# Routing of a mixture of experts shared between VectorE and ScalarE, its bias products placed behind the row list, and gathers issued ahead of scatters

## The diff under test

The schedule routes a group one step earlier and puts a single turn of all combine weights, and all b2 products, behind the row list; blocks of products of zeros (3, 4, 2 and 5 of them) stand between the last steps of TensorE. The gate product takes plain fp32 operands in place of three split terms. ScalarE makes the multiplied one-hots, as Relu(token - token * |count - block|). GpSimd issues the gather of tile j+3 ahead of the scatter of tile j-2, splits w2 of three experts in halves behind the second normalization's statistics, and one more expert's earlier. Loads of the second and third u tile wait for the gathered rows of the tile before. Tiles in SBUF are placed anew. Cut to its core:

```diff
-WARM = (4, 2, 1, 1)
+WARM = (4, 2, 1, 1, 3, 4, 2, 5)
...
-        if 0 <= s - 9 - 6 < BATCH:
-            got += [("gate", s - 9 - 6)]
         if 0 <= s - 9 - 5 < BATCH:
-            got += [("lo", (1, s - 9 - 5))]
+            got += [("gate", s - 9 - 5)]
...
+        if s == 12:
+            got += [("expert_weights", 1)]
         for g, (lo, hi) in enumerate(GROUPS):
+            if s == hi - 1 + 14:
+                got += [("route", g)]
+            if s == BATCH + 14 and g == len(GROUPS) - 1:
+                got += [("warm", 3)]
             if s == hi - 1 + 15:
-                got += [("route", g)]
+                got += [("pos", u) for u in range(lo, hi)] + [("slots", g), ("blocks", g)]
             if s == hi - 1 + 16:
-                got += [("pos", u) for u in range(lo, hi)] + [("slots", g)] + [("turn", u) for u in range(lo, hi)]
-            if s == hi - 1 + 17:
-                got += [("inv", u) for u in range(lo, hi)] + [("b2", u) for u in range(lo, hi)]
-        if s == BATCH + 16:
-            got += [("places", 0)]
+                if hi == BATCH:
+                    got += [("warm", 4)]
+                got += [("inv", u) for u in range(lo, hi)]
+        if s == BATCH + 15:
+            got += [("warm", 5), ("places", 0), ("turn", 0)] + [("b2", u) for k in range(2) for u in range(k, BATCH, 2)]
+            got += [("warm", 6)]
...
+                elif j < U_SLOTS:
+                    sp.wait_ge(rows_landed[j - 1], 32)
...
-            store_combine(0)
-            for u in range(*GROUPS[0]):
-                store_acc(u)
-            store_combine(1)
-            store_combine(2)
-            for u in range(GROUPS[0][1], BATCH):
-                store_acc(u)
+            for g in range(len(GROUPS)):
+                store_combine(g)
...
             load_up(0)
+            for k in range(2):
+                for u in range(k, BATCH, 2):
+                    store_acc(u)
...
+                    if ln and u >= 2:
+                        half_down(D_EARLY + u // 2, u % 2)
...
-                    for n in range(1, D_EARLY):
+                    for n in ((1, 2), (D_EARLY,))[i]:
                         split_down(n)
...
-            split_down(D_EARLY)
-            split_down(D_EARLY + 1)
...
             for j in range(Z_SLOTS):
                 gather_rows(j)
-            for j in range(NT):
-                if D_EARLY + 2 + j < E:
-                    split_down(D_EARLY + 2 + j)
+            split_down(E - 1)
+            for j in range(NT + 2):
                 if j + Z_SLOTS < NT:
                     gather_rows(j + Z_SLOTS)
-                add_rows(j)
+                if j >= 2:
+                    add_rows(j - 2)
...
+                elif step == "blocks":
...
+                            nc.scalar.activation(in_block[:, t % (TT // 2), r], count_sb[:], ACT.Abs,
+                                                 bias=parts_f[:, 1, t, r:r + 1]).then_inc(block_far, 1)
...
+                            nc.scalar.activation(in_block[:, t % (TT // 2), r], in_block[:, t % (TT // 2), r], ACT.Relu,
+                                                 scale=number("minus_token")[:, t:t + 1],
+                                                 bias=number("token")[:, t:t + 1]).then_inc(in_block_done, 1)
...
-                            nc.vector.tensor_scalar(in_block[:, t % (TT // 2), r], count_sb[:], parts_f[:, 1, t, r:r + 1],
-                                                    number("token")[:, t:t + 1], ALU.is_equal, ALU.mult).then_inc(in_lane_done, 1)
...
-                        w = gate_hl[:].rearrange("p k s e -> p k (s e)")
-                        ins = split_sum(ps[:, k * 2 * E:(k + 1) * 2 * E],
-                                        ((z_hi[:, t, 0:P], w[:, 0]), (z_lo[:, t], w[:, 0]), (z_hi[:, t, P:], w[:, 1])))
+                        mm(dst, z[:, 0:P], gate_raw[:, 0], start=True, stop=False)
+                        ins = mm(dst, z[CB:P, P:2 * P], gate_raw[CB:P, 1], start=False, stop=True)
...
-                    for k in range(2):
-                        ins = mm(ps[0:E, k * P:(k + 1) * P], combine[:, 2 * i + k], ident[:], start=True, stop=True)
-                    ins.then_inc(filled, 1)
+                    nc.tensor.transpose(ps[:, 0:P], combine[:].rearrange("p t e -> p (t e)"), ident[:]).then_inc(filled, 1)
...
+                    rows = slice(32 * (i // 2), 32 * (i // 2) + 32)
+                    for k in range(2):
+                        ins = mm(ps[:, k * C:(k + 1) * C], combine_t[rows], b2_sb[rows, 2 * (i % 2) + k],
                                  start=True, stop=True)
```

More of the change, by code:

```diff
@@ L53, in number_columns @@
     out, at = {}, 0
-    for name, n in (("token", TT), ("base", E), ("pair", 2), ("limit", E), ("one_more", E), ("mine", E), ("block", 1),
+    for name, n in (("token", TT), ("minus_token", TT), ("base", E), ("pair", 2), ("limit", E), ("one_more", E), ("mine", E), ("block", 1),
                     ("row", 1), ("tile", NT), ("half", NH), ("pad", NH)):
@@ L162, in conv_attn_moe_kernel @@
 def conv_attn_moe_kernel(nc, x_rows, x_tok, w_qkv0, wc_t, gamma, w_kqv, b_kq, b_v, w_feat, proj_t, proj_b, gate_w,
-                         gate_b, w1, b1, w2, b2, eye, heads, batches, lower, before, count_up, numbers, out):
+                         gate_b, w1, b1, w2, b2_by_block, eye, heads, batches, lower, before, count_up, numbers, out):
     order = schedule()
@@ L212, in conv_attn_moe_kernel @@
         gate_raw = own.tile("gate_raw", [2, E])
-        gate_hl = own.tile("gate_hl", [2, 2, E], F32R)
         gate_b_sb = own.tile("gate_b_sb", [E])
@@ L217, in conv_attn_moe_kernel @@
         gate_stat = own.tile("gate_stat", [4, TT])
-        beats = own.tile("beats", [TT, E, E], BF16)
-        ties = own.tile("ties", [TT, E, E], BF16)
+        beats = own.tile("beats", [TT // 2, E, E], BF16)
+        ties = own.tile("ties", [TT // 2, E, E], BF16)
         rank = own.tile("rank", [TT, E])
@@ L247, in conv_attn_moe_kernel @@
         gate_of = own.tile("gate_of", [8])
-        combine_t = own.tile("combine_t", [2, 2 * P])
-        b2_sb = own.tile("b2_sb", [C])
+        combine_t = own.tile("combine_t", [P])
+        b2_sb = own.tile("b2_sb", [4, C])
         w2_raw = own.tile("w2_raw", [2, KT * C])
@@ L269, in conv_attn_moe_kernel @@
         den = first.tile("den", [2, 2 * H])
-        kq_at = first.at
-        kq = first.tile("kq", [2, 6, CH])
-        v_aug = first.tile("v_aug", [TT, H, AUG])
+        y_at = first.at
         kv_a = first.tile("kv_a", [BATCH, HA * AUG])
@@ L276, in conv_attn_moe_kernel @@
         y_t = first.tile("y_t", [2, 2, 2 * P])
-        split = Region(kq_at, first.at)
+        kq_at = first.at
+        kq = first.tile("kq", [2, 6, CH])
+        v_aug = first.tile("v_aug", [TT, H, AUG])
+        split = Region(y_at, first.at)
         w1_raw = [split.tile(f"w1_raw{k}", [2 * F]) for k in range(2)]
@@ L282, in conv_attn_moe_kernel @@
         kqv_raw = split.tile("kqv_raw", [2, 3 * C])
+        d_at = kq_at
         conv = Region(first.at, end_at)
@@ L287, in conv_attn_moe_kernel @@
         xb = conv.tile("xb", [HH, BATCH * WW])
+        w0a = conv.tile("w0a", [3 * CK])
+        w0b = conv.tile("w0b", [3 * CK])
+        conv.at = max(conv.at, d_at + 4 * 2 * KT * C * (E - D_EARLY + 1))
         q0 = conv.tile("q0", [BATCH, HH, CK])
@@ L297, in conv_attn_moe_kernel @@
         attn_t = conv.tile("attn_t", [T])
-        w0a = conv.tile("w0a", [3 * CK])
-        w0b = conv.tile("w0b", [3 * CK])
         wc_sb = conv.tile("wc_sb", [C])
@@ L302, in conv_attn_moe_kernel @@
         gamma_sb = conv.tile("gamma_sb", [1])
-        ring_at = first.at + 4 * 2 * KT * C * D_EARLY
-        d_all = Region(ring_at - 4 * 2 * KT * C * E, ring_at).tile("d_all", [E, KT * 2 * C], F32R)
+        ring_at = kq_at + 4 * 2 * KT * C * E
+        assert first.at <= ring_at - 4 * 2 * KT * C * D_EARLY
+        d_all = Region(kq_at, ring_at).tile("d_all", [E, KT * 2 * C], F32R)
         second = Region(ring_at, end_at)
@@ L310, in conv_attn_moe_kernel @@
         kp = second.tile("kp", [TT, C])
-        after = Region(second.at, end_at)
-        later = Region(kq_at, ring_at - 4 * 2 * KT * C * E)
+        later = Region(y_at, kq_at)
         y_out = later.tile("y_out", [4, C])
@@ L317, in conv_attn_moe_kernel @@
         u_ring = [ring.tile(f"u_ring{k}", [UROW], F32R) for k in range(U_SLOTS)]
+        z_t = Region(z_at, own.at).tile("z_t", [TT, 2 * P])
         over_z = Region(z_at, own.at)
@@ L323, in conv_attn_moe_kernel @@
         rows_in = [over_kqv.tile(f"rows_in{k}", [2, ROW]) for k in range(Z_SLOTS)]
-        gz_hi = [after.tile(f"gz_hi{k}", [2, 2, P], F32R) for k in range(2)]
-        gz_lo = [after.tile(f"gz_lo{k}", [2, 2, P], F32R) for k in range(2)]
+        gz_hi = [later.tile(f"gz_hi{k}", [2, 2, P], F32R) for k in range(2)]
+        gz_lo = [later.tile(f"gz_lo{k}", [2, 2, P], F32R) for k in range(2)]
         sums = Region(ring_at, second.at)
@@ L405, in conv_attn_moe_kernel @@
```

(73 more changed lines are left out.)

28 lines of the change are left out of this document (9 added, 19 removed).

## The computation

```python
logits = x_flat @ gate_w + gate_b
gates = softmax(logits)
topk_gates, topk_idx = top_k(gates, 2)
topk_gates = topk_gates / (sum(topk_gates) + 1e-09)
combine = sum(topk_gates[:, :, None] * one_hot(topk_idx, E), axis=1)
for e in range(E):
    h = gelu(x_flat @ w1[e] + b1[e])
    y = h @ w2[e] + b2[e]
    out = out + combine[:, e:e + 1] * y
```

## Baseline

| | before |
|---|---|
| median of 3 runs | 487.81 us (485.32 to 492.3) |
| profiled execution, its time | 491.85 us |
| profiled execution, its span | 490.0 us |
| PE, DVE, ACT, POOL busy | 397.8, 255.0, 208.4, 232.2 us |
| granted clock, mean | 0.858 |

### One profiled run, no edit

One profiled execution on the slowest core, in us unless ns is written; L12 is line 12 of the kernel. 1 busy time (PEld: TensorE's weight loads), 2 busy tenths in 40 slices (PEclk: granted clock), 3 DMA queues, 4 the chain that ended last, 5 costly groups with the idle time before them and its releaser, 6 DMA issues.

```text
span 490.0 us, 7127 instructions
## 1 busy us (share of the span) xinstructions
PE 397.8 (81%) x2382; PEld 329.4 (67%) x2382; DVE 255.0 (52%) x628; ACT 208.4 (43%) x522; POOL 232.2 (47%) x200
## 2 busy tenths in 40 slices
PE   8977997999999996366420797989898999998915
PEld 5744454687676775253220697889897989998914
DVE  0178887794432678978730356544535344443400
ACT  1024562534242122000000585577767585875604
POOL 0287789444400214500025138876767576774430
PEclk8567999989999999575555698999999999998966
DMA  7998895000300022311165254777777577773146
GB/s 150 234 343 293 306 305 210 2 1 1 97 1 0 23 64 67 114 34 40 33 225 211 72 162 135 200 216 226 188 227 185 164 221 205 214 243 56 19 75 212
DMA packets 35867, 70.76 MB, mean 144 GB/s; under 512 B 10328, under 2 KB 27320, under 8 KB 31864
## 3 DMA queue, kind: packets, MB, share of 16 engines
q1 hardware_dynamic: 26136, 56.03, 34.3%
q0 software_dynamic: 9696, 14.28, 14.4%
HBM read 50.54 MB, written 19.76 MB: 143 GB/s over the span
## 4 chain that ended last, share of the span: by engine, by line
PE 36%; DVE 17%; DMA 14%; ACT 8%; issue 7%; POOL 7%; ACTq 0%; POOLq 0%; SPq 0%; DVEq 0%
PE bank L1142 8%; DMA rows_in<-z_dram,token_rows 8%; DMA acc_dram<-y_out,token_rows 5%; POOL acc_dram L712 4%; PE bank L1415 3%; ACT h_f L836 3%; ACT h_hi L835 3%; DVE scores_e L918 3%; PE bank L1370 2%; PE bank L1199 2%; POOL rows_in L701 2%; PE bank L1314 2%; PE bank L1285 2%; PE bank L1416 1%; DVE in_block L1060 1%
## 5 line engine op out<-in xcount | busy, mean ns | idle before, releaser
L712 POOL DMA_INDIRECT acc_dram<-y_out,token_rows x46 | 73.6, 1600 | 60.5 <-DVE y_out L1121 50.5
L1113 DVE TENSOR_TENSOR h_lo<-h_f,h_hi 128x512 fp32r<-128x512 f32 x69 | 54.3, 790 | 84.3 <-ACT h_f L836 84.3
L1142 PE MATMUL bank<-gz_hi,u_ring 128*128 128x256 f32 x414 | 88.0, 293 | 7.9 <-DVE gz_lo L1095 4.2
L701 POOL DMA_INDIRECT rows_in<-z_dram,token_rows x46 | 52.6, 1145 | 69.7 <-DVE token_rows L1086 50.4
L1415 PE MATMUL bank<-d_all,h_hi 128*128 x276 | 84.9, 373 | 0.1
L835 ACT ACTIVATE h_hi<-bank,u_ring 128x256 fp32r<-128x256 f32 x138 | 69.2, 501 | 27.6 <-PE bank L1142 27.6
L1142 PEld LDWEIGHTS bank<-gz_hi,u_ring 128*128 128x128 f32 x414 | 72.4, 200 | 9.0 <-issue 8.8
L1142 PE MATMUL bank<-gz_lo,u_ring 128*128 128x256 f32 x276 | 75.4, 290 | 0.0
L1416 PE MATMUL bank<-d_all,h_lo 128*128 x276 | 70.4, 255 | 0.0
L836 ACT ACTIVATE h_f<-bank,u_ring 128x256 f32<-128x256 f32 x138 | 70.0, 507 | 0.0
L1142 PEld LDWEIGHTS bank<-gz_lo,u_ring 128*128 128x128 f32 x276 | 55.3, 200 | 0.0
(11 more groups left out here) (194 smaller groups left out, 792.2 us busy)
## 6 DMA issues: line engine op xcount, KB each, us to landing
u_ring<-u_dram SPq DMA_DIRECT2D x23, 1155.0 KB, 5.5
u_dram<-u_split SPq DMA_DIRECT2D x8, 1155.0 KB, 5.2
w_raw<-in_w_dram SPq DMA_DIRECT2D x8, 768.0 KB, 6.6
w_raw<-in_w_dram POOLq DMA_DIRECT2D x6, 576.0 KB, 4.1
t_tok<-in_x_tok_dram SPq DMA_DIRECT2D x1, 1536.0 KB, 9.3
z_dram<-z_tok SPq DMA_DIRECT2D x8, 192.0 KB, 2.0
acc_dram<-t_tok SPq DMA_DIRECT2D x8, 192.0 KB, 2.2
t_tok<-acc_dram SPq DMA_DIRECT2D x8, 192.0 KB, 4.2
```

What stands on the lines that cost most here:

```text
L701: nc.gpsimd.indirect_dma_start(rows_in[slot][:, k], None, z_dram, bass.IndirectOffsetOnAxis(ap=token_rows[:, h:h + 1], axis=0)).then_inc(r ...
L712: nc.gpsimd.indirect_dma_start(acc_dram, bass.IndirectOffsetOnAxis(ap=token_rows[:, h:h + 1], axis=0), y_out[:, h % 4], None, compute_op=A ...
L1113: nc.vector.tensor_tensor(h_lo[j % 2][:, two], h_f[:, q % 3], h_hi[j % 2][:, two].bitcast(F32), ALU.subtract).then_inc(h_done, 1)
L1142: ins = mm(dst, a, b, start=(k == 0), stop=(k == len(terms) - 1))
```

## Expected

Between about 190 and 268 us serial routing on VectorE was taken to bound the kernel, then TensorE the expert loop. 12.9 + 5 + 4 + 3 - 5 + 8 = about 28 us less gave 460 us, range 448 to 472 us.

## Timing with the edit

Slower: a run takes 0.72% more time than it did.

The changed kernel takes 492.74 us in the median of 20 runs (490.06 to 496.4), the one before 489.43 us (485.32 to 494.42, 20 runs): a ratio of 1.0072, interval 1.0047 to 1.0097. It is slower by under one per cent, where 28 us less were forecast.

A forecast was written before the change was run, and what follows sets the result against it.

The forecast's parts named there:

- the smaller gate product and the missing low parts: In the serial routing stretch, a smaller gate product and no low parts were to give about 3 us.
- ScalarE's share of the one-hots: In the routing, multiplied one-hots costing VectorE 9.8 us go to ScalarE in two passes; counted as 5 us won.
- The b2 blocks and the comparisons: In the routing, b2 products and additions leave the wait chain, 12.9 us; first-group comparisons without GpSimd's splits beside them, some 4 us.
- The row list: At the routing's end, the list of token rows, ready at 252.4 us before, was to come near 228 us.
- What is given back behind the row list: Before the first transposition, register loads now behind the b2 products and eight additions were to lengthen that stretch by about 5 us.
- The fourteen products of zeros: Between the routing's last steps, they were to keep the clock up only until the idle stretch and give nothing.
- The expert loop: Gathers no longer queue behind scatters of unready tiles; of TensorE's 8.9 us waiting for gathered rows, 8 us were counted won.
- output slots held back by late scatters: In the expert loop, scatters two tiles later hold four output slots; 6 us per wait in a dozen tiles, 500 us; slower 0.02.

## Review

### Why the prediction was wrong

**The main cause.** The change shortened two parts of the kernel by 36 us and lengthened three by 35 us, and the largest loss is TensorE's clock. The gate product in plain fp32, taken right behind the transposition that it depends on, let the granted clock fall from 1.00 to 0.50 at 171 us, in the middle of the projections; the last projection started at 215.1 us instead of 190.0 us. With the product later in its step, so that TensorE had no idle gap, the clock still fell, at 178 us, and the kernel took 483.3 us (ratio 0.9901). With the split form of before in that later place, and the low parts that it needs, the clock stayed at full speed to the last projection, at 188.3 us, and the kernel took 474.8 us (0.9742). With the fp32 product left as it was and two products of zeros added ahead of each of its eight steps, the clock held as well and the kernel took 481.4 us (0.985). So the clock, with the gate product that brought it down, cost 16 us of the whole kernel's time (1.0072 less 0.9742, of 489 us). Why products of this form bring the clock down while TensorE is busy stays open.

**The step that failed** is "the smaller gate product and the missing low parts give about 3 us". The product is smaller in number and columns (four with 8 columns instead of six with 16), but not in time: a step's four last 1.23 us, the six split ones 0.67 us. The prediction also started at 190 us and took the projections ahead of the routing as given; that a different product there could cost them the clock had no term in its sum, and it cost 25.1 us up to the last projection, 16 us of them at the end of the kernel.
**ScalarE's share of the one-hots**, counted as 5 us won, was a loss: 23.3 us of ScalarE replaced 9.8 us of VectorE, the copies of the last blocks and the exponentials of the next group queued behind (VectorE waited 12.7 us for those, and 0.9 us with the one-hots back on it), and with the one-hots back on VectorE the row list came 7.5 us earlier and the kernel took 482.4 us (0.9874). The prediction had seen the two passes and priced only the last group. The Trainium skill, in "VectorE: DVE Perf Modes", section "The TRN2 errata — SBUF-src ops pay a fixed extra latency per instruction", gives ScalarE 224 cycles beside the elements, which is 0.29 us for 128 of them by an estimate from that page. The trace is above that: four passes of Abs take 0.32 us each and four of Relu 0.41 us each in the chain of waits, against 0.22 us for VectorE's single instruction.

**The b2 blocks and the comparisons**, counted as 12.9 us and 4 us: the three comparisons of the first group fell from 8.2 us to 3.1 us, 5.1 us won, the last of them from 2.98 us to 0.69 us once GpSimd's splits no longer ran beside it. What the b2 blocks gave by themselves no run isolates. From the last projection to the row list the kernel takes 46.1 us instead of 62.1 us, but a part of that is routing done beside the slow projections: with the split gate product and the clock kept it takes 54.6 us. The row list was forecast near 228 us; it came at 261.2 us, and at 242.9 us with the clock kept.

**What is given back behind the row list** was forecast as 5 us and is 7.3 us. From the end of the last of the eight b2 additions to the first transposition of gathered rows it is 17.0 us in the changed kernel and between 16.9 and 17.2 us in every variant of it that was run, wherever the additions end, and TensorE stood idle for 16.6 us at that place before. The program has the 23 register loads of expert numbers there. That they are what takes the time is read from its order; no run took them out.

**The fourteen products of zeros** between the routing's last steps give nothing and cost nothing that can be told from the noise, as forecast: without them the kernel takes 489.8 us (1.0056, interval 1.0022 to 1.0089). They raise the clock to 1.00 from 251 to 256 us, where TensorE has hardly any other work, and it is back at 0.50 from 257 us; without them it is 0.50 all along.

**The expert loop** was undersized: 8 us forecast, 19.9 us measured. The forecast took TensorE's waits for gathered rows (8.9 us) and put the clock behind them at nothing. Of the 19.9 us, 12.4 us are idle time of TensorE and 7.5 us are its 1334 products done in less time, at a mean granted clock of 0.98 instead of 0.95. With the old order of gathers and scatters alone put back the loop takes 181.5 us, with the splits of w2 alone put back in it 180.7 us, with both 188.8 us, against 178.9 us after and 198.8 us before; TensorE's waits for gathered rows are 1.4, 0, 3.4, 0 and 8.9 us. So order and splits buy much the same thing, rows that have landed in time, and either nearly suffices. About 10 us have another cause in the change that no run isolated. The order also costs 2.6 us behind the loop, because the scatters lag two tiles: 26.0 us from the last product to the end, and 23.4 us with the old order.

The rival that the prediction named, output slots held back by late scatters, didn't slow the loop: ScalarE waited for such a slot 1.5 us in all, TensorE not at all, and the loop got faster. Its price doesn't add up either, as a dozen waits of 6 us are 72 us and not the 40 us between 460 and 500 us. The chance of 7 in 100 for a kernel that isn't faster by over 2% rested on this one part of the kernel and left out the part that decided.

### What to carry to other kernels

Where TensorE is full and at full clock, the clock is something to be kept, and the granted clock is to be read ahead of the place one changes: putting split products into plain fp32 ones of 8 columns halved it for 44 us, up to the last projection, and the new products were the longer ones as well (1.23 us for 0.67 us a step). The same holds for a wait: its price is its length and the slower products behind it. When work moves to an idle engine, price all of it and what queues behind it, not only the last piece. And before a chain of waits is read as a cost, ask whether something else ends at the same moment.

### What the runs showed of the hardware

- The granted clock fell to half while TensorE was busy in 6.00 us of 6.00 us: in the kernel with the gate product at the end of its step the stretch from 174 to 180 us has 31 instructions, no idle time, and a clock of 0.83, and the next one 0.50. Busy time by the profile is no guarantee of the full clock, and the number of instructions doesn't tell either: with products of zeros ahead of each gate product the same stretch also has 31 instructions, at 1.00.
- Two products of zeros in each step, 384 columns each, held it at 1.00 with the same fp32 products beside them. A pair takes 1.30 us at full clock (171.42 to 172.72 us), so eight pairs are at least 10.4 us of added work by an estimate from that row, and the kernel was faster by 2.2% of the time before (0.985 against 1.0072).
- Waits cost clock too: in the expert loop before, TensorE was busy 0.76 us of the 3 us from 375 us, and the granted clock of the next 3 us was 0.50 (13 products) where it had been 1.00 (27 products).
- A comparison of VectorE (the ties masked by a table) on 128 x 512 bf16 took 2.98 us beside GpSimd's splits and 0.69 us without them; one of 128 x 256 took 0.42 us in both kernels.
